# Attention maxima as a ninth row of Q, a norm in two halves, late butterflies, and expert gates spread by DMA in a four-layer kernel

## The chip, the cores and the metric

The kernel runs on one core of one Trainium2 chip. The metric is the device time of one execution in microseconds (us), lower is better. The core has five engines that run their own instruction streams and meet through semaphores: PE (matrix products), DVE (vector), ACT (scalar activations), POOL (GpSimd) and SP (which here only issues DMAs). DMAs are carried by 16 DMA engines.

## The reference

Four residual layers run one after the other over `x`, 16 sequences of 128 rows by 128 features, with a context of 120 rows per sequence. Cut to what matters here:

```python
# layer 1: 16-head attention, head size 8, on the context
attn = softmax(einsum('bhnd,bhmd->bhnm', q, k) * scale);  out = attn @ v;  out @ Wo.T + bo
# layer 2: mixture of 16 experts, every expert computed for every row
logits = xn @ wg + bg
vals, idx = top_k(logits, 4);  gates = softmax(vals)
gate_full = einsum('tke,tk->te', one_hot(idx, 16), gates)     # (rows, experts), zero but for four
h = einsum('th,ehd->etd', xn, w1) + b1
a = minimum(h[..., ::2], 7);  b = clip(h[..., 1::2], -7, 7)
y = einsum('eti,eih->eth', a * sigmoid(1.702 * a) * (b + 1), w2) + b2
t = einsum('eth,te->th', y, gate_full)
# layer 3: one-head attention on the context.  layer 4: x @ W_exp, two products of 9 butterfly
# stages around a gelu, @ W_con.  Before each layer a layernorm, after it x = x + tanh(g) * layer(x)
```

## The kernel before, in words

Everything is written by hand, one program per engine, and the order of each program is the order of the work. `NB` = 16 sequences are taken in `G` = 4 groups of `GB` = 4; a group has `GT` = 512 rows.

**Attention (layer 1).** Scores are computed twice for each sequence `b`: once with rows on partitions (L717), from which DVE takes the maximum over the context (`maxima`, L1078), and once transposed (L710), from which ACT takes the exponential. The maxima are turned by PE (`turn_max`, L725) and DVE adds them to a copy `qm` of the sequence's queries (`less_maxima`, L1084), rows of zeros and ones in `ks` and `qs` making the product subtract them. `phase(b, half)` on PE interleaves the second product of sequence `b` with the first of sequence `b + 2`; `values` (L736), `turn_heads` (L745), `turn_attn` (L752) and `project` (L756) finish a sequence one and two steps later. The heads' eight features are spread to partitions 0 to 7, 32 to 39, 64 to 71 and 96 to 103 by DMAs from SP, four per group of sequences for the keys (`stack_k`, L232) and four for the queries (`stack_q`, L238), each from 32 partitions to 8.

**Side work in that stage.** DVE also adds a bias to the residual rows (`biased_rows`, L1059), prepares the experts' biases, and copies out the matrices `pick_e` (`picks`, L1072). POOL splits the experts' first weights into two parts (L358, L359), then multiplies out 18 butterfly stages of three operations each (L327, L331, L335), whose coefficients it fetches from HBM, one row of 4 KB spread over 128 partitions per stage (L301).

**Mixture (layer 2), with layer 3 inside it.** For group `g` and expert `e`, PE computes two products of three matmuls each (`up`, L828 to L830), ACT two activations (L573, L577), and PE spreads the expert's gate over 128 partitions by a matmul (`gate`, L835): `gt` holds the gates as rows, in two parts, and `pick_e[:, e, :]` is a matrix that picks the rows of expert `e`. DVE multiplies the first activation with that gate, which it reads from PSUM (L1279), and clips the second (L1282), POOL multiplies the two (L400, `product`), and PE adds the expert's output to a bank (`down`, L843), `LAG` = 3 experts behind `up`. Layer 3 of the group before, and the router of the group after, are put between the experts at fixed places (`XT_AT`, `LG_AT` and so on).

**Layer 4** follows for all groups, with the last group of layer 3 inside it.

## Time and profile before

| What | us |
|---|---|
| Time, median of 2 runs (450.00 to 453.16) | 451.58 |
| The profiled execution's own time | 440.36 |
| Its span, first to last instruction | 438.6 |
| First and last start of the experts' first matmul, L828 | 161.7 and 372.0 |
| Busy: PE, DVE, POOL, ACT | 378.2, 263.0, 218.0, 198.5 |

Three stages can be told apart by the lines that run: the start and the attention up to 161.7 us, the mixture from there to 374 us, and the last layer to 438.6 us. A busy share is an average over stages, so each stage is read by itself; a wait is named by the instruction that ended it.

### The profile page before, as it was taken

The page shows a single profiled execution, that of the slowest core. Times are in us where ns is not written, and L with a number is a line of the kernel's source. Part 1 is how long each engine was busy: PE and PEld are TensorE (multiplying, and loading weights), DVE is VectorE, ACT ScalarE, POOL GpSimd, SP SyncE. Part 2 cuts the span into 40 slices and gives each one's busy share as a digit, 9 for nine tenths or more (in the row PEclk, how much of TensorE's full clock was granted, in tenths as well). Part 3 has the DMA queues.
Part 4 walks back from the last instruction along what each step waited for, and adds up shares of the span by engine and source line. Part 5 has one row for each costly group of instructions (what it writes and reads, how often), then busy time and mean ns, then how long its engine had stood idle before and what let it go on. Part 6 is the DMA issues. An engine that isn't in the chain of part 4 may idle for free.

```text
span 438.6 us, 7130 instructions
## 1 busy us (share of the span) xinstructions
PE 378.2 (86%) x2654; PEld 244.1 (56%) x2654; DVE 263.0 (60%) x690; ACT 198.5 (45%) x372; POOL 218.0 (50%) x205
## 2 busy tenths in 40 slices
PE   5587689768798987999999999999999999578774
PEld 3244567556576764565556555565555555235554
DVE  8762567885978246565478755786657734642501
ACT  2142035533554325457544475454854556135222
POOL 6879899889696212644435334354244534300000
PEclk9796658986997558999999999999999999978999
DMA  8844343735443000000000000000000000000001
GB/s 261 162 66 112 100 136 111 135 100 144 98 136 108 1 1 1 0 2 0 0 0 1 1 1 1 0 0 2 0 0 0 2 0 1 0 1 0 24 25 48
DMA packets 7425, 19.55 MB, mean 45 GB/s; under 512 B 1208, under 2 KB 2396, under 8 KB 7264
## 3 DMA queue, kind: packets, MB, share of 16 engines
q0 software_dynamic: 3168, 11.54, 9.2%
q1 hardware_dynamic: 3504, 6.56, 6.9%
q10 hardware_dynamic: 720, 1.01, 0.7%
q8 instruction: 21, 0.34, 0.3%
q14 instruction: 12, 0.10, 0.1%
HBM read 16.02 MB, written 1.05 MB: 39 GB/s over the span
## 4 chain that ended last, share of the span: by engine, by line
PE 67%; DVE 14%; ACT 6%; DMA 6%; issue 3%; SPq 3%; POOL 1%; ACTq 0%; DVEq 0%
PE bank L843 12%; PE bank L710 6%; PE bank L828 6%; PE bank L829 6%; PE bank L830 6%; PE bank L835 5%; PE bank L736 4%; PE bank L952 4%; PE bank L963 3%; DMA rings<-qt_row 3%; DMA rows<-in_rows 3%; PE bank L717 2%; DVE nt L1078 2%; SPq L238 2%; ACT x_sb L615 2%
## 5 line engine op out<-in xcount | busy, mean ns | idle before, releaser
L1279 DVE SCALAR_TENSOR_TENSOR rings<-rings,bank 128x512 f32<-128x512 f32 x64 | 43.8, 685 | 72.3 <-ACT rings L573 59.0
L400 POOL TENSOR_TENSOR rings<-rings 128x512 f32<-128x512 f32 x32 | 41.1, 1285 | 79.5 <-DVE rings L1282 71.0
L573 ACT ACTIVATE rings<-bank,b1c 128x512 f32<-128x512 f32 x64 | 44.1, 689 | 78.6 <-PE bank L830 78.3
L828 PE MATMUL bank<-xhl,w_hi 128*128 128x512 f32 x128 | 76.2, 595 | 0.0
L400 POOL TENSOR_TENSOR wide<-rings 128x512 f32<-128x512 f32 x32 | 41.9, 1308 | 47.7 <-DVE rings L1282 34.0
L1078 DVE TENSOR_REDUCE nt<-bank 128x4 f32<-128x480 f32 x64 | 40.0, 650 | 29.2 <-PE bank L717 29.2
L710 PE MATMUL bank<-rings,ks 32*120 32x128 f32 x512 | 47.3, 335 | 6.5 <-DVE nt L1078 5.2
L829 PE MATMUL bank<-xhl,w_lo 128*128 128x512 f32 x128 | 51.5, 402 | 0.0
L830 PE MATMUL bank<-xhl,w_hi 128*128 128x512 f32 x128 | 51.3, 400 | 0.0
L717 PE MATMUL bank<-ks,rings 32*128 32x120 f32 x512 | 45.3, 324 | 4.2 <-ACT qt_row L454 2.9
L710 PEld LDWEIGHTS bank<-rings,ks 32*120 32x120 f32 x512 | 40.2, 227 | 13.2 <-issue 10.4
L577 ACT ACTIVATE rings<-bank,b1c 128x512 f32<-128x512 f32 x64 | 44.0, 688 | 1.4 <-PE bank L830 0.6
L717 PEld LDWEIGHTS bank<-ks,rings 32*128 32x128 f32 x512 | 38.5, 224 | 6.8 <-ACT qt_row L454 3.7
L310 POOL TENSOR_TENSOR cs<-cs,minus_half 128x4 f32<-128x4 f32 (+4 forms) x9 | 16.2, 1798 | 39.7 <-DVE cs L1005 36.7
L828 PEld LDWEIGHTS bank<-xhl,w_hi 128*128 128x128 f32 x128 | 24.7, 193 | 18.1 <-issue 14.8
L843 PE MATMUL bank<-rings,x_sb 128*128 128x512 f32 x64 | 34.7, 626 | 0.0
L843 PE MATMUL bank<-wide,x_sb 128*128 128x512 f32 x64 | 34.5, 624 | 0.0
L829 PEld LDWEIGHTS bank<-xhl,w_lo 128*128 128x128 f32 x128 | 24.7, 193 | 17.2 <-issue 14.3
L835 PE MATMUL bank<-gt,pick_e 32*128 32x512 f32 x64 | 32.0, 503 | 0.7 <-ACT gt L519 0.7
L491 ACT ACTIVATE rings<-bank 120x512 f32<-120x512 f32 x32 | 17.4, 594 | 26.6 <-PE bank L710 26.6
L830 PEld LDWEIGHTS bank<-xhl,w_hi 128*128 128x128 f32 x128 | 24.6, 192 | 6.1
L1282 DVE TENSOR_SCALAR rings<-rings 128x512 f32<-128x512 f32 x64 | 27.6, 431 | 0.0
(188 smaller groups left out, 680.5 us busy)
## 6 DMA issues: line engine op xcount, KB each, us to landing
bw<-in_flies POOLq DMA_DIRECT2D x18, 512.0 KB, 4.1
bw<-in_L_ffn_w POOLq DMA_DIRECT2D x4, 512.0 KB, 5.8
x_sb<-in_x SPq DMA_DIRECT2D x4, 256.0 KB, 6.7
rings<-qt_row SPq DMA_DIRECT2D x16, 64.0 KB
x_sb<-in_L_ffn_w SPq DMA_DIRECT2D x1, 1024.0 KB, 4.8
out<-xr SPq DMA_DIRECT2D x4, 256.0 KB, 2.4
wide<-in_ctx ACTq DMA_DIRECT2D x4, 240.0 KB, 7.1
ks<-kt_row SPq DMA_DIRECT2D x16, 60.0 KB
```

The lines of the kernel that those rows point to most:

```text
L400: pool.tensor_tensor(es[e % len(es)], eq[:, e % 2, :], ec[:, e % 2, :], ALU.mult).then_inc(s["m_s"], 1)
L573: act.activation(esg[:, e % 2, :], SB[1 + e % 2][:, :], ACT.Gelu_apprx_sigmoid, bias=b1c[:, 0, e:e + 1]).then_inc(s["m_sg"], 1)
L577: act.activation(eb[:, e % 2, :], (SB[3], PK)[e % 2][:, :], ACT.Identity, bias=b1c[:, 1, e:e + 1]).then_inc(s["m_eb"], 1)
L710: mm = pe.matmul(turned_bank(b, gg)[0:M, r * P:(r + 1) * P], ks[32 * gg:32 * gg + 32, i, r, mc], qm[32 * gg:32 * gg + 32, b % 2, r, :], st ...
L717: mm = pe.matmul(score_bank(ahead, n)[:, r * M:(r + 1) * M], qs[rows32, ia, r, ta], ks[rows32, ia, r, ma], start=True, stop=True)
L828: pe.matmul(bk[:, :], w1_hi[:, e, branch, :], low(g), start=True, stop=False)
L829: pe.matmul(bk[:, :], w1_lo[:, e, branch, :], high(g), start=False, stop=False)
L830: pe.matmul(bk[:, :], w1_hi[:, e, branch, :], high(g), start=False, stop=True).then_inc(s[done], 1)
L835: pe.matmul(GBK[e % 2][:, :], pick_e[:, e, :], gt[:, :], start=True, stop=True).then_inc(s["m_gb"], 1)
L843: pe.matmul(Y[:, :], w2_sb[:, e, :], es[e % len(es)], start=False, stop=(e == E - 1), skip_group_check=True).then_inc(s["m_y"], 1)
L1078: dve.tensor_reduce(nt[:, OF[n], HD:HD + HR], score_bank(b, n)[:, 0:HR * M].rearrange("p (r m) -> p r m", r=HR), AX.X, ALU.max, negate=Tru ...
L1279: dve.scalar_tensor_tensor(eq[:, j, :], esg[:, j, :], GELU_LIMIT, (PQ, PO)[j][:, :], ALU.min, ALU.mult).then_inc(s["m_eq"], 1)
```

## The change: what it does

- **Gates.** `gate` on PE and `pick_e` are gone. ACT copies the turned gates of a group to `gt`, 16 rows of 512, and SP issues one DMA per expert and group, 64 in all, that reads row `e` of `gt` (one partition, 2 KB) 128 times and writes `gates[:, n % 4, :]`, 128 partitions of 2 KB (256 KB). Four such buffers are used in turn: a DMA waits for the product of four experts before. DVE reads the gate from there. The two banks that come free make the banks of `up` three deep (`HA`, `HB_`). The gates are no longer split in two parts.
- **Maxima.** `less_maxima` and `qm` are gone. The turned maxima, 16 rows of 128, are copied by ACT (`turned_max`) to `mxr`, and a DMA per sequence from SP (`stack_max`) puts them on partitions 8, 40, 72 and 104 of `qs`, the ninth row under each head group. The second product reads nine rows, the first eight.
- **Buffers for the stacks.** Queries and keys of all four groups have their own rows (`q_rows`, `k_rows`), so ACT no longer waits for a stack before it writes the next. `stack_q` of the first group is issued before `stack_k` of the second; the queries of groups 2 and 3 are computed after the first scores.
- **Elsewhere.** The bias rows and the expert bias go from DVE to POOL, ahead of the weight split. The last `LATE` = 4 of the 18 butterfly stages are put between POOL's products of the first group, one operation per expert. The norm of the mixture's input is made in two halves of 8 sequences in place of 12 and 4, and the first group's router starts one sequence earlier.

The core of the diff (left out: the same moves in the other engines' programs, which the list above tells):

```diff
             def stack_q(g):
                 for i in range(HG):
                     sp.dma_start(qs[32 * i:32 * i + HD, g % 2, :, :],
-                                 qt_row[32 * i:32 * i + 32, g % 2, :]
+                                 q_rows[g][32 * i:32 * i + 32, :]
                                  ).then_inc(s[f"qs_ld{g % 2}"], 16)
...
+            def stack_max(b):
+                sp.wait_ge(s["mxr_rdy"], b + 1)
+                sp.dma_start(qs[HD:P:32, (b // GB) % 2, :, b % GB * P:(b % GB + 1) * P], mxr[:, b % 2, :]
+                             ).then_inc(s[f"mx_ld{b % 2}"], 16)
+
+            for b in range(NB):
+                stack_max(b)
+                g = b // GB + 1
+                if b == 2:
+                    sp.wait_ge(s["xr_rdy"], G)
+                    sp.dma_start(w2_sb[:, :, :], a["L0_ffn_w2"]).then_inc(s["ld_w2"], 16)
+                if b % GB == 0 and 2 <= g < G:
+                    sp.wait_ge(s["kt_rdy"], g + 1)
+                    sp.wait_ge(s["st_mm"], (g - 1) * GB * HG)
+                    stack_k(g)
+                if b % GB == 1 and 2 <= g < G:
+                    sp.wait_ge(s["qt_rdy"], g + 1)
+                    stack_q(g)
+
+            for g in range(G):
+                for e in range(E):
+                    n = g * E + e
+                    if e == 0:
+                        sp.wait_ge(s["m_gt"], g + 1)
+                    need(sp, "m_eq", n + 1 - NG)
+                    sp.dma_start(gates[:, n % NG, :], gt[e:e + 1, g % 2, :].unsqueeze(1).to_broadcast([1, P, GT])
+                                 ).then_inc(s[f"m_gate{n % NG}"], 16)
...
+            for k in range(2 * STAGES - LATE):
+                for op in range(3):
+                    stage(k, op)
+                if k == STAGES:
+                    inverse_root(2, HALF, True)
...
                 for e in range(E):
                     product(g, e)
-                    if e == LAG - 1 and first(g):
-                        inverse_root(3, GB, True)
+                    if first(g) and e < 3 * LATE:
+                        stage(2 * STAGES - LATE + e // 3, e % 3)
...
+            def turned_max(b):
+                act.wait_ge(s["nt_turned"], b + 1)
+                need(act, f"mx_ld{b % 2}", 16 * (b // 2))
+                act.activation(mxr[:, b % 2, :], TP[0:HG * HR, 0:P], ACT.Copy).then_inc(s["mxr_rdy"], 1)
...
-                    pe.wait_ge(s["ntq_rdy"], b + 1)
+                    pe.wait_ge(s[f"mx_ld{b % 2}"], 16 * (b // 2 + 1))
...
-            def gate(g, e):
-
-                need(pe, "m_eq", g * E + e - 1)
-                pe.matmul(GBK[e % 2][:, :], pick_e[:, e, :], gt[:, :], start=True, stop=True).then_inc(s["m_gb"], 1)
...
                     dve.wait_ge(s["m_sg"], n)
-                    dve.wait_ge(s["m_gb"], n)
+                    dve.wait_ge(s[f"m_gate{(n - 1) % NG}"], 16 * ((n - 1) // NG + 1))
                     need(dve, "m_s", n - 2)
-                    dve.scalar_tensor_tensor(eq[:, j, :], esg[:, j, :], GELU_LIMIT, (PQ, PO)[j][:, :],
+                    dve.scalar_tensor_tensor(eq[:, j, :], esg[:, j, :], GELU_LIMIT, gates[:, (n - 1) % NG, :],
                                              ALU.min, ALU.mult).then_inc(s["m_eq"], 1)
```

What this does to the order of instructions is shown at three places. On PE in the mixture, one expert ahead of the change (`xhl` holds a group's input, `x_sb` the experts' second weights):

```order
L843 MATMUL bank<-wide,x_sb 128x512 [waits m_s]
L828 MATMUL bank<-xhl,w_hi 128x512 [waits m_sg]
L829 MATMUL bank<-xhl,w_lo 128x512
L830 MATMUL bank<-xhl,w_hi 128x512
L828 MATMUL bank<-xhl,w_hi 128x512 [waits m_eb]
L829 MATMUL bank<-xhl,w_lo 128x512
L830 MATMUL bank<-xhl,w_hi 128x512
L835 MATMUL bank<-gt,pick_e 128x512 [waits m_eq]
```

and the same expert with the change, where lines have other numbers:

```order
L883 MATMUL bank<-wide,x_sb 128x512 [waits m_s]
L872 MATMUL bank<-xhl,w_hi 128x512 [waits m_sg]
L873 MATMUL bank<-xhl,w_lo 128x512
L874 MATMUL bank<-xhl,w_hi 128x512
L872 MATMUL bank<-xhl,w_hi 128x512 [waits m_eb]
L873 MATMUL bank<-xhl,w_lo 128x512
L874 MATMUL bank<-xhl,w_hi 128x512
```

One matmul of the eight is gone, and with it PE's wait for the product of the expert before.

On SP, the end of the queue before the change (`rings` holds the stacked queries, `x_sb<-in_L_ffn_w` is the load of the experts' second weights):

```order
L232 DMA ks<-kt_row 8x4x480 x4
L238 DMA rings<-qt_row 8x4x512 x4
L262 DMA x_sb<-in_L_ffn_w 128x2048
L267 DMA out<-xr 128x512 x4
```

and with it, from the sixth sequence on:

```order
L263 DMA rings<-mxr 4x4x128 [waits mxr_rdy]
L244 DMA rings<-rings 8x4x512 [waits qt_rdy]
L244 DMA rings<-rings 8x4x512 x3
L263 DMA rings<-mxr 4x4x128 [waits mxr_rdy] x3
L238 DMA ks<-gates 8x4x480 [waits st_mm,kt_rdy]
L238 DMA ks<-gates 8x4x480 x3
L263 DMA rings<-mxr 4x4x128 [waits mxr_rdy]
...
L287 DMA gates<-gt 128x1x512 [waits m_gt]
L287 DMA gates<-gt 128x1x512 x3
L287 DMA gates<-gt 128x1x512 [waits m_eq] x12
```

The small DMAs of the maxima stand between the stacks, and the 64 DMAs of the gates behind them.

On POOL at the tenth butterfly stage (the first of the second product, which reads `wdn`), where the norm's inverse root now stands between two stages, with the change:

```order
L351 TENSOR_TENSOR bft<-bw,wdn 128x512 [waits bw_ld1]
L355 TENSOR_TENSOR bfx<-bw,wdn 128x512
L359 TENSOR_TENSOR bfly<-bft,bfx 128x512 [waits pool_own]
L325 DMA bw<-in_flies 128x1024 [waits pool_own]
L334 TENSOR_TENSOR cs<-cs,minus_half 128x2x8 [waits ln2_var]
L351 TENSOR_TENSOR bft<-bw,bfly 128x512 [waits bw_ld0]
```

Before the change that operation stood behind all 18 stages; POOL now waits for DVE's variances after the tenth.

## Rows read from the trace of the kernel before

**Rows 1.** The page: granted clock and DMA share in 40 slices of the span.

```profile
PEclk9796658986997558999999999999999999978999
DMA  8844343735443000000000000000000000000001
```

**Rows 2.** Timeline of PE within one expert: start, duration, what.

```profile
228.91 0.40 PE L830 MATMUL bank<-xhl,w_hi 128*128 128x512 f32 x1
229.24 0.50 PE L835 MATMUL bank<-gt,pick_e 32*128 32x512 f32 x1
```

**Rows 3.** The chain that ended last, in the mixture: start, duration, what.

```profile
225.81 1.05 PE bank L840 x2
226.86 1.06 PE bank L843 x2
229.74 1.06 PE bank L843 x2
...
279.98 1.05 PE bank L840 x2
```

**Rows 4.** Single lines: first and last start of L828 and of L1279, durations min/median/max.

```profile
L828 PE MATMUL bank<-xhl,w_hi x128: 393/597/802, 161.7 to 372.0; 128*128 128x512 f32 x128
...
L1279 DVE SCALAR_TENSOR_TENSOR rings<-rings,bank x64: 672/686/690, 170.5 to 373.4; 128x512 f32<-128x512 f32 x64
```

**Rows 5.** The same chain in the attention: values of three sequences, and the stacks.

```profile
24.00 0.67 SPq L238
...
29.00 6.25 DMA rings<-qt_row
...
59.41 1.86 PE bank L736 x32
...
119.09 1.08 PE bank L736 x32
124.00 1.08 PE bank L736 x32
...
158.08 1.97 PE bank L736 x32
```

**Rows 6.** Groups by line, shape kept apart: busy us, mean ns | idle before.

```profile
L1084 DVE TENSOR_TENSOR rings<-rings,bank 128x512 f32<-128x512 f32 x16 | 11.0, 687 | 5.7 <-PE bank L725 5.6
...
L1059 DVE TENSOR_TENSOR xr<-x_sb,rows 128x512 f32<-128x512 f32 x4 | 5.5, 1373 | 0.0
```

**Rows 7.** Timeline of PE in one undisturbed sequence: the maxima turned, the last matmuls.

```profile
118.51 0.33 PE L725 MATMUL bank<-ident,nt 128*128 128x128 f32 x1 [0.66 <-DVE nt L1078]
...
121.78 0.38 PE L745 MATMUL bank<-ident,ot 128*128 128x128 f32 x2
```

**Rows 8.** Single lines: POOL's butterfly operations and products.

```profile
L327 POOL TENSOR_TENSOR bft<-bw,bfly x17: 1257/1276/1592, 49.2 to 133.4; 128x512 f32<-128x512 f32 x17
...
L400 POOL TENSOR_TENSOR rings<-rings x32: 1270/1286/1301, 171.7 to 368.8; 128x512 f32<-128x512 f32 x32
```

**Rows 9.** DMA issues: size, median us from issue to landing (none where it lacks).

```profile
bw<-in_flies POOLq DMA_DIRECT2D x18, 512.0 KB, 4.1
...
rings<-qt_row SPq DMA_DIRECT2D x16, 64.0 KB
out<-xr SPq DMA_DIRECT2D x4, 256.0 KB, 2.4
```

**Rows 10.** Windows: busy us by engine, granted clock, DMA share, GB/s.

```profile
8.00:9.00 1.00, 1.00 (x4) 0.80 (x3) 1.00 (x6) 0.66 (x1) 0.27 (x1) 1.00 1.05 402
...
24.00:25.20 1.20, 0.51 (x2) 0.30 (x2) 1.20 (x4) 0.60 (x1) 1.04 (x4) 1.00 0.00 0
...
28.00:29.00 1.00, 1.00 (x6) 0.87 (x5) 0.19 (x1) 0.76 (x3) 0.10 (x1) 1.00 0.52 51
```

**Rows 11.** Single lines: two DVE operations that read two tensors of SBUF.

```profile
L1218 DVE SCALAR_TENSOR_TENSOR xr<-wide,tg,xr x4: 751/1344/1354, 227.1 to 382.7; 128x512 f32<-128x512 f32 x4
...
L1335 DVE TENSOR_TENSOR xr<-xr,bcd x4: 681/684/685, 389.2 to 414.9; 128x512 f32<-128x512 f32 x4
```

More of the change, by code:

```diff
@@ L85, in flamingo_layers @@
         which = sb("which", [P, 32])
-        pick_e = sb("pick_e", [32, E, P], F32R)
+        NG = 4
+        gates = sb("gates", [P, NG, GT])
         NW = 7
@@ L372, in _, with stage @@
             pool.wait_ge(s["ld_ffn"], 16 * 2)
-            for k in range(2 * STAGES):
+            def stage(k, op):
                 n = NQ + k
-                fetched(n)
                 w, down = bw[:, n % 2, :], k >= STAGES
@@ L585, in mixture @@
                         high_t(g + 1)
-                    if e == CX_AT and first(g):
+                    if e == E - 2 and first(g):
                         turned_down()
@@ L715, in phase @@
                             n = 2 * half + j
-                            rows32 = slice(32 * OF[n], 32 * OF[n] + 32)
-                            mm = pe.matmul(score_bank(ahead, n)[:, r * M:(r + 1) * M], qs[rows32, ia, r, ta],
-                                           ks[rows32, ia, r, ma], start=True, stop=True)
+                            eight = slice(32 * OF[n], 32 * OF[n] + HD)
+                            mm = pe.matmul(score_bank(ahead, n)[:, r * M:(r + 1) * M], qs[eight, ia, r, ta],
+                                           ks[eight, ia, r, ma], start=True, stop=True)
                             if r == HR - 1:
@@ L779, in turn_gates @@
                 for u in range(GB):
-                    mm = pe.transpose((SB[0] if first(g) else TP)[0:2 * E, u * P:(u + 1) * P], ghl[:, u, :], ident[:, :])
+                    mm = pe.transpose((SB[0] if first(g) else TP)[0:E, u * P:(u + 1) * P], gf[:, u, :], ident[:, :])
                 mm.then_inc(s["m_g_turned"], 1)
+            both_values(2)
             phase(-2, 0)
+            queries(2)
+            turn_rows0(3)
+            queries(3)
+            pe.wait_ge(s["us_rdy"], 1)
+            pe.wait_ge(s["qt_rdy"], G)
+            pe.matmul(bank[2][:, 0:HC], ubs[:, 1, :], ident[0:HC, 0:HC], start=True, stop=True).then_inc(s["ub_turned"], 1)
             keys(3)
+            pe.wait_ge(s["ub_rdy"], 1)
             phase(-2, 1)
@@ L911, in mixture @@
                         logits(g + 1)
-                    if e == CX_AT and first(g):
+                    if e == E - 2 and first(g):
                         turn_down()
```

237 lines of the change are left out of this document (100 added, 137 removed).

## Prediction

> **What bounds the kernel now.** I read the page first [rows 1]. A slice is 11 us: the first 15 slices hold the start and the attention, the next 19 the mixture, the last 6 layer 4. In the mixture the clock stands at full speed (2.4 GHz) and the DMA row at zero: a stage bound by engines, with idle transfer hardware. In the attention the clock falls to 5 to 8 tenths in several slices, after stretches in which PE waited, so each wait there is paid for again by matmuls at 1.2 GHz.
>
> The chain of waits says what binds within the mixture: it steps from one L843 to the next, 2.88 us per plain expert, and from one group's L840 to the next in 54.17 us, 3.39 us per expert with layer 3 and the router between [rows 3]. That is PE's own queue. Its last piece per expert is the gate, L835, which starts 0.33 us after the matmul before it and lasts 0.50 us [rows 2]. The mixture runs from 161.7 us to DVE's last gated product, started at 373.4 us; 438.6 - 373.4 = 65.2 us follow it [rows 4].
>
> In the attention the chain shows an undisturbed pitch of 124.00 - 119.09 = 4.91 us per sequence, where the 15 pitches from 59.41 to 158.08 us took 98.7 us, 6.58 each [rows 5]. So 25 us of that stage are waits and slow clock. Earlier, eight issues from 24.00 us on and the landing at 29.00 + 6.25 = 35.25 us hold up the queries of the third group.
>
> **The gates by DMA: the term that decides.** Taken off PE: 64 gate matmuls at 0.33 to 0.50 us [rows 2], I take 0.43, so 27 us (21 to 32). Put in their place: 64 DMAs of 256 KB, each of which reads one row of 2 KB, in one partition, 128 times. DVE waits for each; behind DVE's product wait POOL's product, PE's `down`, and through the activation's ring ACT and at last `up`. Four buffers hide latency, not rate: the next DMA of a buffer is issued when a product is done, so if one gate costs p to transfer, the stage runs at max(p, the engines' pitch) per expert.
>
> The price of p isn't in the trace, since nothing there reads one partition many times. The nearest rows are of two kinds:
> - The butterfly coefficients are one row spread over 128 partitions, 512 KB in 4.1 us from issue to landing [rows 9], but their row lies in HBM. If the source is not a limit, 256 KB take at most half of that, 2.1 us, and less in a stream: in the window 8 to 9 us 402 GB/s were moved [rows 10], which is 0.65 us per gate. This is the lower end, and hidden.
> - The stacks move within SBUF, from the same queue, with the same pieces of 2 KB, and they touch few partitions on one side, the destination. Eight of 64 KB are issued from 24.00 us, none of their bytes move before 25.20 us, and the last lands at 35.25 us [rows 5, 9, 10]: 524,288 bytes in 10.05 us, 52 GB/s. In the window 28 to 29 us, with nothing else in flight, it is 51 GB/s at a DMA share of 0.52 [rows 10], half of the engines in use, and these at a quarter of what engines reach at 8 to 9 us (402 / 16 / 1.05 = 24 GB/s each). So it isn't the DMA engines: eight partitions of SBUF take about 52 GB/s, twice the rate of one engine.
>
> A gate leans on one partition, on the side that is read. If one partition could give all that eight could take, p = 262,144 / 52,200 = 5.0 us; if an eighth, 40 us. I take a half, 26 GB/s, because the eight behave like two entrances of one engine's rate each, and one partition can lie behind only one: p = 10.0 us. That reading is as fast as writing there, and no faster, is my assumption.
>
> The Trainium skill's page "SBUF — State Buffer", section "Door 1: The DMA port swizzle", states that a port of 27.2 GB/s serves groups of four neighbouring partitions (0 to 3 and 32 to 35 share one). By that rule the stacks' eight partitions are two ports, 54 GB/s, and the trace's 51 to 52 agrees; a gate would take 9.6 us as an estimate, and the 64 of them 617 us.
>
> Sum for the stage: 64 x 10.0 = 640 us, from the first issue to the last landing, plus 1.2 us before the first bytes move [rows 10]. PE has then 2.5 us of work in 10, and everything else in the mixture is hidden under the transfers.
>
> **The attention.** Taken off DVE: 16 `less_maxima`, 11.0 us, and four bias rows, 5.5 us [rows 6], besides `pick_e` and small copies. In exchange each sequence's maxima take a way of four steps: turned by PE (0.33 us), copied by ACT (0.3 us, an estimate: under half of the 0.69 us that L1084 took for four times the columns, [rows 6]), issued by SP (0.67 us, as L238 in [rows 5]), landed. From the start of the turn at 118.51 us to the end of the sequence's last matmuls at 121.78 + 0.38 us there are 3.65 us [rows 7]. The way costs 0.33 + 0.3 + about 2.4 us (the fastest landing shown, [rows 9]) = 3.0 us: hidden, with little left. At 4.1 us, the coefficients' landing, it would be 1.1 us late, 17 us over 16 sequences; at under 2.4 nothing changes. SP's queue is passed too: `stack_k` and `stack_q` of two groups, four issues of 0.67 us and some 5 us of transfer each, stand ahead of a sequence's maxima four times, and the load of the second expert weights once; I charge 1.5 us each, 8 us. What is gained is the 25 us of waits and, at the start, up to 5 us in which ACT no longer waits for stacks: 30 - 8 = 22 us. The bounds are 5 us (the ways all late) and 30.
>
> POOL could take this back: its first split of weights now stands behind four bias adds (1.37 us each at DVE, 5.5 us) and a wait for DVE. The butterflies began at 49.2 us and the last stage at 133.4 us [rows 8], 84.2 / 17 = 4.95 us per stage; the 14 that stay ahead end near 49.2 + 5.5 + 14 x 4.95 = 124 us. The mixture then starts at 161.7 - 22 = 140 us, POOL in time. The inverse root is due two sequences before the end of the attention and stands behind ten stages, at 104 us: in time too.
>
> Edits with one answer: the halved norm and the earlier router bring the gates to their first use some 5 us earlier, which the slow transfers make worthless; the gates unsplit save a few DVE copies beside PE; the late butterflies cost POOL 12 x 1.28 us in the first group [rows 8], hidden under 10 us per expert.
>
> **Sum.** 140 us to the mixture, 3 us to the first gates' issue, 1.2 + 640 for the gates, 65.2 after the last: a span of 849 us. The profiled execution's time is 1.8 us above its span, and the median of the runs 11.2 us above that: 862 us. I see a slower clock in layer 4, after a PE that idles, as a few us more and leave it out.
>
> **The rivals.**
> - *One partition read is no limit* (on the other side: faster). For it: the coefficients' 4.1 us, the same shape of DMA but for the source; and that the stacks' rate was measured on writes. Against it: 51 GB/s with half of the engines in use, in SBUF. The gates would then hide behind the engines, with PE's pitch at 2.88 - 0.43 = 2.45 us: 438.6 - 22 - 27 = 390 us. DVE may stand in the way: L1279 read its gate from PSUM and took 672 to 690 ns each time, but operations that read two SBUF tensors took 681 to 685 ns with POOL at rest (L1335) and up to 1354 ns beside it (L1218) [rows 4, 11]. L1279 becomes such a one. If DVE's 0.69 and POOL's 1.29 us [rows 4, 8] must take turns, 1.98 us of a 2.45 us pitch are bound, and a product can come up to 0.65 us later (1344 - 690 ns); I let a third of that reach PE, 0 to 0.2 us per expert, up to 13 us. With POOL's late stages and the gates' latency at each group's start some 5 us in all: a span of 395, a time of 408 us (386 to 432). The same page's section "Who interferes with whom" states that a DVE instruction with two SBUF inputs contends with a GpSimd one that reads SBUF; L1218 and L1335 agree. This rival holds as long as a gate takes under some 2.9 us.
> - *One partition gives all of the 52 GB/s* (slower by less). For it: all eight stacks run at one rate though they write four different sets of partitions, so the limit may lie in the path. 64 x 5.0 = 321 us: 140 + 3 + 1 + 321 + 65 = 530, a time of 543 us. The point from which the change loses: 451.6 - 13 - 140 - 4 - 65 = 229 us for 64 gates, 3.6 us each, 73 GB/s from one partition.
>
> **How the numbers follow.** Forecast, gates at about 26 GB/s: 0.55, with its own range of 740 (32 GB/s) to 930 (24 GB/s, one engine's rate). The free read: 0.39, nearly all of it faster. All of the 52: 0.06. The two large cases lie on both sides of 451.6, so the range has to reach from one to the other: 388 to 930, which leaves out the slowest prices (an eighth of 52) and the best of the free read. Faster by over 2% 0.38, slower 0.60, within 2% (about what a measurement of this kernel can tell from no change) 0.02. The predicted time is 862 us.
>
> **What would show it.** In the profile after: the DMA row no longer zero in the mixture but busy, at 25 to 30 GB/s; DVE's gated product waiting for a DMA of `gates`, near 7 us per expert; PE's share in those slices at a quarter with a low clock; the chain made of gates' DMAs. If instead the chain still steps through `down` on PE, the free read holds, and the gated product's mean shows whether DVE and POOL take turns. In the attention: no chain piece of bias rows, pitches near 5 us, and the second product's wait for its maxima short; the free read would be wrong about the attention if that wait exceeds 1 us per sequence.

## The result and the profile after

The changed kernel takes **797.41 us** (median of 11 runs, 794.29 to 803.99) where the kernel before took 446.06 us in the same comparison: a ratio of 1.8127, 95% interval 1.8046 to 1.8209. Some executions of a kernel fall into a slower state, and ratios here compare the others alone (437 to 442 us for the kernel before), so a ratio is not the quotient of two medians. The forecast was 862 us, slower, with the gates' DMAs as the reason. The profiled execution took 798.14 us with a span of 796.3.

The page of the changed kernel: granted clock and DMA share in 40 slices of 19.9 us, what the 16 DMA engines moved in each, the gates' row of the DMA issues (count, size, median us from issue to landing), and the chain's shares by engine.

```profile
PEclk9955555557656766756586776657766567575889
DMA  7444431107998989888898888989889888894000
GB/s 197 80 145 130 109 100 55 56 1 24 27 56 50 36 38 27 32 32 29 35 28 34 31 32 33 27 36 27 33 37 27 34 27 34 36 27 16 0 18 36
...
DMA 58%; PE 22%; issue 10%; DVE 5%; ACT 3%; SPq 1%; POOL 0%; ACTq 0%; DVEq 0%
...
gates<-gt SPq DMA_DIRECT2D x64, 256.0 KB, 28.5
```

In [rows 1] the DMA row was zero through the mixture; here it is 8 or 9 tenths from the eleventh slice to the 36th, and yet only 27 to 56 GB/s move there. The chain, which in [rows 3] stepped from one matmul of PE to the next, is made of DMAs. The DMA engines are busy and slow, as if each transfer waited at one of its ends; the experiments below ask which.

The first expert, the issues of the gates and the gated product of the changed kernel (first and last start; below the last row, what DVE waited for):

```profile
L872 PE MATMUL bank<-xhl,w_hi x128: 392/628/1415, 176.7 to 704.2; 128*128 128x512 f32 x128
...
L287 SPq DMA_DIRECT2D gates<-gt x64: 556/8074/9891, 180.8 to 702.3; - x64
...
L1277 DVE SCALAR_TENSOR_TENSOR rings<-rings,gates x64: 681/692/694, 192.9 to 729.4; 128x512 f32<-128x512 f32 x64
its engine sat idle before it (us, times) until:
  issue: 273.6, 43
  DMA gates<-gt: 138.7, 20
```

In [rows 4] the gated products ran from 170.5 to 373.4 us, 202.9 / 63 = 3.22 us per expert. Here they take 729.4 - 192.9 = 536.5 us, **8.52 us per gate**, 262,144 bytes in 8.52 us or 30.8 GB/s. DVE stood idle before them for 412 of these us, much of it put down to "issue"; since the steps keep to the pace of the transfers, I read that too as waiting for a gate. What follows the last product is 796.3 - 729.4 = 66.9 us.

**Surprise: the attention lost too.** The mixture's first expert starts at 176.7 us, not at the 140 forecast, nor at the 161.7 of [rows 4]. The chain of the changed kernel in the attention (start, duration, what) shows an even step, and it is long:

```profile
75.94 1.87 PE bank L775 x32
83.70 1.86 PE bank L775 x32
```

The steps are 7.75 us for most of the stage, and the values take 1.87 us where the undisturbed ones of [rows 5] took 1.08. Windows in that stretch (columns as in [rows 10]: PE's busy time comes first, the granted clock is the third number from the end), first the kernel before, then the changed one:

```profile
70.00:80.00 10.00, 9.17 (x207) 7.33 (x207) 8.21 (x19) 6.19 (x17) 9.21 (x9) 1.00 0.43 134
80.00:90.00 10.00, 7.24 (x171) 5.62 (x169) 8.36 (x19) 5.14 (x14) 7.92 (x9) 1.00 0.77 138
```

```profile
70.00:80.00 10.00, 10.00 (x139) 8.04 (x135) 3.54 (x8) 3.91 (x11) 8.97 (x10) 0.50 0.53 139
80.00:90.00 10.00, 10.00 (x128) 7.84 (x126) 5.42 (x13) 4.63 (x13) 7.35 (x8) 0.50 0.52 99
```

In these windows PE waited before and ran at 2.4 GHz; now it never waits, is busy 10.00 us of 10, and runs at 1.2 GHz. The idle time is gone, filled by matmuls that take longer, and the stage is slower.

### The profile page after: what moved, and what is told of

It is laid out like the page before. It is cut to its first block, busy times and chain, and to the rows that moved or that the text cites. A ratio compares the mean times of both kernels' runs of the same rounds, so it can differ in the third digit from the quotient of the medians.

```text
span 796.3 us, 7072 instructions
## 1 busy us (share of the span) xinstructions
PE 460.7 (58%) x2590; PEld 300.5 (38%) x2590; DVE 240.2 (30%) x650; ACT 196.3 (25%) x388; POOL 216.7 (27%) x208
## 4 chain that ended last, share of the span: by engine, by line
DMA 58%; PE 22%; issue 10%; DVE 5%; ACT 3%; SPq 1%; POOL 0%; ACTq 0%; DVEq 0%
DMA gates<-gt 55%; PE bank L749 7%; PE bank L775 4%; PE bank L990 3%; PE bank L1001 2%; DMA rows<-in_rows 2%; PE bank L795 1%; PE bank L756 1%; ACT rings L625 1%; ACT x_sb L664 1%; DVE rings L1277 1%; PE bank L791 1%; DMA rings<-mxr 1%; PE bank L784 1%; DMA rings<-qt_row 1%
## 5 line engine op out<-in xcount | busy, mean ns | idle before, releaser
L1277 DVE SCALAR_TENSOR_TENSOR rings<-rings,gates 128x512 f32<-128x512 f32 x64 | 44.3, 692 | 412.3 <-issue 273.6
L625 ACT ACTIVATE rings<-bank,cols 128x512 f32<-128x512 f32 x64 | 44.0, 687 | 374.0 <-DVE rings L1277 363.4
L872 PE MATMUL bank<-xhl,w_hi 128*128 128x512 f32 x128 | 104.7, 818 | 0.0
L883 PE MATMUL bank<-rings,x_sb 128*128 128x512 f32 x64 | 57.5, 998 | 57.6 <-POOL rings L439 57.6
L749 PE MATMUL bank<-rings,ks 9*120 9x128 f32 x512 | 66.2, 434 | 2.9 <-DVE nt L1091 1.9
L756 PE MATMUL bank<-ks,rings 8*128 8x120 f32 x512 | 62.9, 417 | 2.0 <-DMA rings<-qt_row 1.5
L874 PE MATMUL bank<-xhl,w_hi 128*128 128x512 f32 x128 | 62.5, 489 | 0.0
L749 PEld LDWEIGHTS bank<-rings,ks 9*120 9x120 f32 x512 | 56.5, 313 | 12.0 <-issue 10.4
L756 PEld LDWEIGHTS bank<-ks,rings 8*128 8x128 f32 x512 | 54.2, 306 | 3.6 <-issue 2.9
L872 PEld LDWEIGHTS bank<-xhl,w_hi 128*128 128x128 f32 x128 | 34.4, 269 | 29.4 <-issue 24.6
L629 ACT ACTIVATE rings<-bank,b1c 128x512 f32<-128x512 f32 x64 | 43.6, 681 | 0.7 <-PE bank L874 0.6
L874 PEld LDWEIGHTS bank<-xhl,w_hi 128*128 128x128 f32 x128 | 32.9, 257 | 9.0
## 6 DMA issues: line engine op xcount, KB each, us to landing
gates<-gt SPq DMA_DIRECT2D x64, 256.0 KB, 28.5
```

What stands on the lines that cost most here:

```text
L625: act.activation(esg[:, e % 2, :], HA[n % 3][:, :], ACT.Gelu_apprx_sigmoid, bias=b1_in[:, 0, e:e + 1]).then_inc(s["m_sg"], 1)
L629: act.activation(eb[:, e % 2, :], HB_[n % 3][:, :], ACT.Identity, bias=b1c[:, e:e + 1]).then_inc(s["m_eb"], 1)
L749: mm = pe.matmul(turned_bank(b, gg)[0:M, r * P:(r + 1) * P], ks[32 * gg:32 * gg + HD + 1, i, r, mc], qs[32 * gg:32 * gg + HD + 1, i, r, tc ...
L756: mm = pe.matmul(score_bank(ahead, n)[:, r * M:(r + 1) * M], qs[eight, ia, r, ta], ks[eight, ia, r, ma], start=True, stop=True)
L872: pe.matmul(bk[:, :], w1_hi[:, e, branch, :], low(g), start=True, stop=False)
L874: pe.matmul(bk[:, :], w1_hi[:, e, branch, :], high(g), start=False, stop=True).then_inc(s[done], 1)
```

## The experiments

Two questions were open: what sets the rate of the gates, and what keeps the clock low. Each kernel was compared with the kernel before on its own chip; where a new kernel's time stands without a ratio, it was executed once. An expectation below that says "the values' turn" means the first product of the scores: the two matmuls whose rows were cut or widened are the two products of the scores, L717 (8 or 32 rows) and L710 (9, 12 or 32).

### The clock: rows cut in the kernel before

```diff
-                            mm = pe.matmul(turned_bank(b, gg)[...], ks[32 * gg:32 * gg + 32, i, r, mc],
-                                           qm[32 * gg:32 * gg + 32, b % 2, r, :], ...)
+                            mm = pe.matmul(turned_bank(b, gg)[...], ks[32 * gg:32 * gg + HD + HR, i, r, mc],
+                                           qm[32 * gg:32 * gg + HD + HR, b % 2, r, :], ...)
-                            rows32 = slice(32 * OF[n], 32 * OF[n] + 32)
+                            rows32 = slice(32 * OF[n], 32 * OF[n] + HD)
```

> The kernel before, with only the rows of two attention products cut as in the change: the second product of the scores reads 12 rows of each head group in place of 32, the values' turn 8 in place of 32. The rows cut off hold zeros, so the result is the same, and no wait changes. Theory (few rows keep the clock low): the granted clock of the attention falls to 0.50 nearly throughout, the values' matmuls take 1.9 us per sequence in place of 1.08, the mixture's first L828 moves from 161.7 to 172 to 180 us and the time grows by 10 to 18 us. Rival (the clock follows the pattern of waits, which is unchanged here): L828 at 160 to 164 us, time within 2 us of before.

Measured: 473.09 us against 440.99, ratio 1.0714 (1.0636 to 1.0791). Its first expert and a window of its attention:

```profile
L828 PE MATMUL bank<-xhl,w_hi x128: 392/565/1415, 184.8 to 398.3; 128*128 128x512 f32 x128
...
80.00:90.00 10.00, 10.00 (x139) 7.87 (x139) 5.75 (x14) 3.77 (x10) 8.09 (x8) 0.50 0.72 126
```

Nothing else was touched: the same matmuls, waits and data, since what was cut held zeros. The clock stays at 0.50 in all windows of 10 us from 50 to 180 us, and the mixture starts 23.1 us later and the time grows by 32 us, both more than the 10 to 18 us of the theory. The rival falls.

### The clock: 32 rows in the changed kernel

```diff
-                            mm = pe.matmul(turned_bank(b, gg)[...], ks[32 * gg:32 * gg + HD + 1, i, r, mc],
-                                           qs[32 * gg:32 * gg + HD + 1, i, r, tc], ...)
+                            mm = pe.matmul(turned_bank(b, gg)[...], ks[32 * gg:32 * gg + 32, i, r, mc],
+                                           qs[32 * gg:32 * gg + 32, i, r, tc], ...)
-                            eight = slice(32 * OF[n], 32 * OF[n] + HD)
+                            eight = slice(32 * OF[n], 32 * OF[n] + 32)
+            pool.memset(qs[:, :, :, :], 0.0).then_inc(s["qs_zero"], 1)
```

> The changed kernel with 32 rows again in the second product of the scores and in the values' turn, where it has 9 and 8 (the added rows of the queries are set to zero once by POOL, those of the values are zero already; in the keys' rows of the same place nothing that the softmax would see is added). Gates stay slow. Theory (few rows keep the clock low): the granted clock of the attention rises from 0.50 to 0.8 or more, the pitch falls from 7.75 us to 5 to 5.5 us, the first expert L872 moves from 176.7 to 135 to 150 us, the time from 797 to 757 to 772 us. Rival (the order of the changed kernel itself, a PE that never waits, is what the low clock goes with): clock 0.50, L872 at 176 us, 797 us.

Measured: 769.7 us. First expert and windows:

```profile
L874 PE MATMUL bank<-xhl,w_hi x128: 392/628/1415, 150.4 to 678.5; 128*128 128x512 f32 x128
...
80.00:90.00 10.00, 8.59 (x204) 6.90 (x204) 6.69 (x16) 6.04 (x18) 8.90 (x9) 1.00 0.46 138
...
110.00:120.00 10.00, 8.63 (x200) 6.91 (x204) 6.87 (x17) 6.30 (x18) 9.60 (x7) 1.00 0.33 102
```

The attention gives back 176.7 - 150.4 = 26.3 us, and the clock is 1.00 while PE waits 1.4 us in 10. So rows, not waits, held the clock down. The time is as the theory had it, the first expert just outside its 135 to 150; the pitch is 4.91 us in undisturbed sequences but 6.1 on average, where it gave 5 to 5.5. What is left of the attention's gain is 161.7 - 150.4 = 11 us.

These 11 us are not saved waits. From 45 us to the first expert (PE's busy time and the clock), the kernel before and this one, and then this one's wait for the maxima's DMAs (us, times, longest):

```profile
45.00:161.70 116.70, 96.37 (x1604) 76.50 (x1600) 76.32 (x171) 49.27 (x127) 87.11 (x82) 0.76 0.36 98
```

```profile
45.00:150.40 105.40, 83.07 (x1583) 66.13 (x1581) 56.99 (x154) 51.16 (x143) 77.39 (x73) 0.86 0.42 112
...
PE bank L751 <- DMA rings<-mxr: 8.4, 5, 3.7
```

PE stood idle for 20.3 us before and for 22.3 now; what is shorter is its busy time, at a higher clock. Between 45 and 150 us it waited 15.5 us for DVE's maxima before, and waits 7.1 us for them and 8.4 for the DMAs that carry them now.

### The gates: two DMAs under way in place of four

```diff
-                    need(sp, "m_eq", n + 1 - NG)
+                    need(sp, "m_eq", n + 1 - 2)
```

> The changed kernel with two gate DMAs under way in place of four: each waits for the product of two experts before. Theory (a rate is the limit): the pitch stays near 8.5 us per gate, the landing after issue falls from 28.5 to about 15 to 18 us, time 795 to 830 us. Rival (a latency of 28.5 us per DMA is the limit, of which four overlap): 14 to 15.5 us per gate, time about 1150 to 1250 us.

Measured: 829.14 us. Its gated product and the gates' row of its DMA issues:

```profile
L1277 DVE SCALAR_TENSOR_TENSOR rings<-rings,gates x64: 691/692/694, 195.2 to 757.3; 128x512 f32<-128x512 f32 x64
...
gates<-gt SPq DMA_DIRECT2D x64, 256.0 KB, 18.4
```

8.92 us per gate, and the landing falls from 28.5 to 18.4 us, as the theory had it but for 0.4 us: a rate, not a latency.

### The gates: 60 of the 64 left out

```diff
-                    need(sp, "m_eq", n + 1 - NG)
-                    sp.dma_start(gates[:, n % NG, :], ...)
+                    if n < NG:
+                        sp.dma_start(gates[:, n % NG, :], ...)
```

> The changed kernel with the first four gate DMAs alone; the other 60 are left out, so the experts of all groups are weighted with four rows of gates. What is left is the change without its transfers. Theory (the transfers alone make the mixture slow): span 796 less 60 times 8.52 us plus the engines' own pitch, near 50 us per group: a time of 425 to 460 us, with the first expert at 176 us as in the changed kernel. Rival (something else in the new order, such as POOL's late stages or the deeper banks, costs a good part): over 480 us.

Measured: 481.8 us, above the theory's 460 and at the rival's 480. The gated products run from 193.1 to 412.6 us, 3.48 us per expert, no faster than the 3.22 before (the four gates that are left come at their old rate; from the fourth product on it is 3.18). The transfers carry the loss of the mixture; but without them, and without the gate matmuls on PE, nothing is won either. The next kernel goes into that.

### The gates: eight copies, four partitions apart

```diff
-                    sp.dma_start(gates[:, n % NG, :], gt[e:e + 1, g % 2, :].unsqueeze(1).to_broadcast([1, P, GT])
+                    at = 32 * (e // 4) + e % 4
+                    sp.dma_start(gates[:, n % NG, :], gt[at:at + 29:4, g % 2, :].unsqueeze(1).to_broadcast([8, 16, GT])
```

> The changed kernel, with each gate row kept eight times, in partitions four apart, so that a gate's DMA reads eight partitions 16 times each in place of one partition 128 times. Size and number of the DMAs and of their 2 KB pieces stay. Theory (the partition that is read is the limit, 30.8 GB/s): eight of them give 100 GB/s or more, a gate takes 1.1 to 2.6 us, hidden behind the engines; the groups take 48 to 54 us each and the time is 430 to 465 us. Rival (what limits is the DMA itself: 128 pieces written from one queue, or the broadcast form, wherever they are read): 8.5 us per gate and 797 us still.

Measured: 462.40 us against 440.99, ratio 1.0502 (1.0463 to 1.0542). (`gf` and `gt` hold eight copies of each gate, and the second bias is spread to the same 128 rows.) Where the source lies decides 797 - 462 = 335 us. The gated products now take 186.3 to 393.7 us, 3.29 us each, so the gates are hidden, and yet the mixture is as long as before. Groups of this kernel by line (busy us, mean ns), the gated product and DVE's clip behind it:

```profile
L1281 DVE SCALAR_TENSOR_TENSOR rings<-rings,gates 128x512 f32<-128x512 f32 x64 | 54.9, 858 | 39.1 <-ACT rings L626 31.1 <-issue 5.1 <-DMA gates<-gt 1.4
L1284 DVE TENSOR_SCALAR rings<-rings 128x512 f32<-128x512 f32 x64 | 45.0, 704 | 0.7 <-ACT rings L630 0.7
```

Before they took 685 ns (the median of 686 is in [rows 4]) and 431:

```profile
L1282 DVE TENSOR_SCALAR rings<-rings 128x512 f32<-128x512 f32 x64 | 27.6, 431 | 0.0
```

Its timeline in the first group, DVE and then POOL, shows who is in the way:

```profile
203.38 1.76 DVE L1281 SCALAR_TENSOR_TENSOR rings<-rings,gates 128x512 f32<-128x512 f32 x1
205.06 1.51 DVE L1284 TENSOR_SCALAR rings<-rings 128x512 f32<-128x512 f32 x1
206.49 1.76 DVE L1281 SCALAR_TENSOR_TENSOR rings<-rings,gates 128x512 f32<-128x512 f32 x1
```

```profile
203.13 1.46 POOL L356 TENSOR_TENSOR bfx<-bw,bfly 128x512 f32<-128x512 f32 x1
204.55 1.74 POOL L440 TENSOR_TENSOR rings<-rings 128x512 f32<-128x512 f32 x1
206.24 1.46 POOL L360 TENSOR_TENSOR bfly<-bft,bfx 128x512 f32<-128x512 f32 x1
```

The two engines alternate: 204.55 us POOL, 205.06 DVE, 206.24 POOL, 206.49 DVE, and an operation of 0.69 us takes 1.76, one of 0.43 takes 1.51. In all DVE is busy (54.9 + 45.0) - 71.4 = 28.5 us longer with these two operations than before (43.8 and 27.6 us). The DMAs' traffic is not the cause: with 60 of them left out the product took 878 ns.

Read by group, from one group's first product to the next, that sum is not the whole account. 17.5 of the 28.5 us fall into the first group, where the late butterflies run beside the products: DVE is busy there for 49.2 of 54.2 us, and the group takes 8.0 us longer than before. In the second and third DVE is not full (43.7 of 55.3 us and 41.3 of 54.3), and these groups took 54.2 and 53.9 us before. There PE, relieved of 16 matmuls, waits once in each, 7.4 and 6.9 us, at the end of a run of small DVE operations, the norms of layer 3 and the router; 16 gate matmuls at 0.43 to 0.50 us are 7 to 8 us. The second group of this kernel, and then of the kernel before:

```profile
PE bank L906 <- DVE gw L1128: 7.4, 1, 7.4
```

```profile
PE bank L865 <- DVE gw L1121: 0.8, 1, 0.8
```

Only the last group is shorter, 43.6 us for 48.7. So DVE takes back what PE was relieved of, in the first group by sharing with POOL, in the next two by that run. What fast gates give without the late butterflies, or with the run placed earlier, was not tried.

### The gates: which partitions

Four kernels differ only in the slice of `gt` that a DMA reads, and where the copies of a row lie:

```diff
 one_apart:     gt[8 * e:8 * e + 1]      128 reads of one partition, consecutive experts eight apart
 spread4_near:  gt[8 * e:8 * e + 4]      32 reads of each of four neighbours
 eight_near:    gt[8 * e:8 * e + 8]      16 reads of each of eight neighbours
 spread4_apart: gt[at:at + 13:4]         32 reads of each of four, four apart
```

> Four copies of each gate row in partitions four apart (e, e + 4, e + 8, e + 12 within a quarter), 32 reads of each. Theory A (a group of four neighbouring partitions is what gives 30.8 GB/s): four such groups are read, 123 GB/s, 2.1 us per gate, near the engines' pitch: time 460 to 480 us. Theory B (the single partition is what gives 30.8 GB/s): the same 2.1 us, 460 to 480 us.

> Four copies of each gate row in four neighbouring partitions (8e to 8e + 3), 32 reads of each. Theory A (a group of four neighbouring partitions gives 30.8 GB/s): no gain over one copy, 8.5 us per gate, 790 to 805 us. Theory B (the single partition gives 30.8 GB/s): four give 123 GB/s, the same 460 to 480 us as with the four copies apart.

> One copy of each gate row, as in the changed kernel, but expert e's in partition 8e in place of e, so that the DMAs that follow one another read partitions eight apart. With four copies in neighbouring partitions (8e to 8e + 3) the pitch was 4.96 us per gate, 52.8 GB/s. Theory (the limit belongs to the place that one DMA reads, one partition 30.8 GB/s, a neighbourhood of four 52.8): the pitch stays 8.5 us, time about 800 us. Rival (the limit belongs to a neighbourhood of four partitions, 30.8 GB/s, and DMAs that overlap draw on two neighbourhoods when consecutive experts are apart): a pitch of 4.5 to 6 us here too, with one copy, time 540 to 640 us.

> Eight copies of each gate row in eight neighbouring partitions, 8e to 8e + 7, 16 reads of each. Theory (52.8 GB/s belong to a neighbourhood of four partitions): eight read two of those, about 100 GB/s, 2.5 us per gate, hidden behind the engines: 460 to 475 us. Rival (eight neighbouring partitions together give the 52 GB/s at which the stacks were written into eight such): 5.0 us per gate, 575 to 595 us.

Measured, with the pitch from the first and last start of the gated product:

| Kernel | Time, us | Products, us | Pitch, us | GB/s |
|---|---|---|---|---|
| changed kernel | 797.41 | 192.9 to 729.4 | 8.52 | 30.8 |
| one_apart | 566.4 | 191.8 to 494.6 | 4.81 | 54.5 |
| spread4_near | 584.76 | 200.4 to 512.9 | 4.96 | 52.8 |
| eight_near | 489.49 | 189.0 to 422.6 | 3.71 | 70.7 |
| spread4_apart | 466.37 | 187.2 to 399.8 | 3.37 | 77.8 |

(GB/s is 262,144 bytes over the pitch; where engines set the pitch, in the last two at least in part, it is no limit of the transfer.) Four copies among neighbours came between the theories A and B, and that was the reason for one_apart: *one* copy, placed so that the next DMA reads elsewhere, is as fast as four neighbouring ones. What made both faster than the changed kernel is that consecutive DMAs read different neighbourhoods, groups of four neighbouring partitions, and overlap. In the changed kernel itself the same shows in the starts of the gated products:

```profile
293.50 0.69 DVE L1277 SCALAR_TENSOR_TENSOR rings<-rings,gates 128x512 f32<-128x512 f32 x1 [3.94 <-issue]
303.23 0.69 DVE L1277 SCALAR_TENSOR_TENSOR rings<-rings,gates 128x512 f32<-128x512 f32 x1 [5.73 <-DMA gates<-gt]
312.84 0.69 DVE L1277 SCALAR_TENSOR_TENSOR rings<-rings,gates 128x512 f32<-128x512 f32 x1 [7.00 <-DMA gates<-gt]
322.62 0.69 DVE L1277 SCALAR_TENSOR_TENSOR rings<-rings,gates 128x512 f32<-128x512 f32 x1 [8.75 <-issue]
325.48 0.69 DVE L1277 SCALAR_TENSOR_TENSOR rings<-rings,gates 128x512 f32<-128x512 f32 x1 [1.83 <-issue]
```

Steps of 9.73, 9.61 and 9.78 us, then one of 2.86: experts 4k to 4k + 3 share a neighbourhood, and the step to the last of each four is short. Of the 63 steps these 16 take 4.7 us on average, the other 47 9.8 (9.0 to 10.3). Windows of the changed kernel early in its mixture (one neighbourhood in reach) and at the short step, then of one_apart in mid-mixture (DMA share and GB/s stand last):

```profile
206.00:208.00 2.00, 2.00 (x5) 1.12 (x4) 0.00 (x0) 0.00 (x0) 0.32 (x1) 0.50 0.93 28
...
322.00:324.00 2.00, 0.00 (x0) 0.00 (x0) 1.03 (x2) 0.59 (x2) 0.22 (x1) 0.78 0.77 66
```

```profile
300.00:320.00 20.00, 12.30 (x41) 8.27 (x42) 11.54 (x34) 6.65 (x10) 6.30 (x5) 0.74 0.87 56
```

At the short step the rate rises to 66 GB/s, over twice what one neighbourhood gives: the next four experts' neighbourhood is then read as well (that it begins while the last four are being finished is my reading of the rate).

So 27 to 28 GB/s, and 56: one neighbourhood, and two. Why two at a time and not more, with about three DMAs under way (15.6 us from issue to landing at a pitch of 4.81 in one_apart), no run shows.

For eight_near neither the theory (2.5 us) nor the rival (5.0) came out. A pitch mixes transfers, their overlap and the engines; what a DMA draws is seen at the start of the mixture, while the first gates are awaited. Windows of spread4_near, of eight_near and of spread4_apart there:

```profile
194.00:196.00 2.00, 0.00 (x0) 0.00 (x0) 0.00 (x0) 0.00 (x0) 0.00 (x0) 1.00 0.24 25
```

```profile
184.00:186.00 2.00, 2.00 (x11) 1.59 (x10) 1.05 (x9) 1.75 (x4) 0.00 (x0) 1.00 0.48 49
```

```profile
184.00:186.00 2.00, 2.00 (x10) 1.59 (x10) 1.65 (x10) 1.99 (x5) 0.00 (x0) 1.00 0.26 100
```

Four neighbours give 25 GB/s, no more than one partition; eight neighbours, two neighbourhoods, 49; four partitions in four neighbourhoods 100, with as small a share of the DMA engines busy as for the four neighbours (four DMA engines at the 24 GB/s each that the window 8 to 9 us of [rows 10] gives would reach no more). So the rate goes by the number of neighbourhoods read, not by partitions, copies or DMA engines: theory A had the unit right and missed the overlap. Eight neighbourhoods (after_spread8) gave 138 to 140 from 186 to 192 us, so something else limits there; what, was not asked.

### Both repairs, and PE's gates with the new attention

The first kernel joins the edits of after_spread8 and after_rows32. The second keeps the new attention with 32 rows and goes back to PE's gates (two parts, two banks per branch), the late butterflies staying where the change put them:

```diff
+            def gate(g, e):
+                need(pe, "m_eq", g * E + e - 1)
+                pe.matmul(GBK[e % 2][:, :], pick_e[:, e:e + 1].to_broadcast([32, P]), gt[:, g % 2, :], ...)
...
-                    dve.scalar_tensor_tensor(eq[:, j, :], esg[:, j, :], GELU_LIMIT, gates[:, (n - 1) % NG, :],
+                    dve.scalar_tensor_tensor(eq[:, j, :], esg[:, j, :], GELU_LIMIT, GBK[j][:, :],
```

> The changed kernel with both repairs: eight copies of each gate row and 32 rows in both products of the attention. Theory (the two losses are independent): 462 less 27 to 42 us, so 420 to 435 us, faster than the kernel before by 2 to 6 per cent. Rival (what the attention gains is lost to POOL, whose splits and butterflies are then late, or to DVE and POOL taking turns in the first group): 440 us or more.

> The attention of the changed kernel with 32 rows in its products, and the gates as in the kernel before: spread by a matmul of PE into PSUM, in two parts, and two banks per branch of the first product (the matrix that picks an expert's rows is read from 16 columns by repeating one of them, in place of being written out). Theory (the attention alone is worth what the start of the mixture moves, 161.7 to 150 to 155 us; gates by DMA, once fast, gain nothing over PE's): 428 to 436 us, the same as or a little less than the 434 of the kernel with eight copies and 32 rows. Rival (PE's gates cost the 27 us that the sum gave them, so the kernel with eight copies is ahead by some 10 us or more): 444 us or more.

Measured: spread8_rows32 434.24 us against 441.60, ratio 0.9838 (0.9793 to 0.9884); pe_gates_rows32 433.46 against 449.03, ratio 0.9736 (0.9626 to 0.9846). Both are faster than the kernel before, by 1.2 to 2.1 and by 1.5 to 3.7 per cent, and their intervals meet, so that neither is shown to be ahead of the other. The second is as its theory had it, the first at the slow end of its own (420 to 435 us). Gates by DMA, even once they are hidden, gain nothing over gates by PE here. First expert of pe_gates_rows32, and the same two groups of DVE as above:

```profile
L867 PE MATMUL bank<-xhl,w_hi x128: 392/500/798, 148.1 to 358.9; 128*128 128x512 f32 x128
...
L1286 DVE SCALAR_TENSOR_TENSOR rings<-rings,bank 128x512 f32<-128x512 f32 x64 | 43.7, 683 | 55.5 <-ACT rings L619 38.0 <-PE bank L873 14.4 <-POOL rings L433 2.5
...
L1289 DVE TENSOR_SCALAR rings<-rings 128x512 f32<-128x512 f32 x64 | 34.8, 544 | 0.0
```

With the gate read from PSUM, beside the same late butterflies, the product is back at 683 ns, and the clip at 544, between the two. From first to last L867 it is 358.9 - 148.1 = 210.8 us, as before (372.0 - 161.7 = 210.3).

### The maxima issued by ACT

```diff
                 act.activation(mxr[:, b % 2, :], TP[0:HG * HR, 0:P], ACT.Copy).then_inc(s["mxr_rdy"], 1)
+                act.wait_ge(s["mxr_rdy"], b + 1)
+                act.dma_start(qs[HD:P:32, (b // GB) % 2, :, b % GB * P:(b % GB + 1) * P], mxr[:, b % 2, :]
+                              ).then_inc(s[f"mx_ld{b % 2}"], 16)
```

> The kernel with the gates by PE and 32 rows in the attention's products, but with the DMA of each sequence's maxima issued by ACT, right behind its copy of the turned maxima, in place of SP, where stacks stand ahead of some. In the run with SP's queue the chain held several pieces 'DMA rings<-mxr' of 3.0 to 5.1 us and one behind four stacks, and PE waited 9.3 us in all for them. Theory (SP's queue is part of what the attention still loses): the chain shows no stacks ahead of the maxima, PE's wait for them falls to under 4 us, the first L828-like matmul of the mixture moves from 148.1 to 140 to 145 us and the ratio to before from 0.974 to 0.95 to 0.965. Rival (the way of the maxima itself, 3 us and more from the copy to the landing, is what is late, whoever issues it): wait of 8 us or more, start at 147 us or later, ratio 0.97 to 0.98.

Measured: 438.37 us against 445.32, ratio 0.9886 (0.9787 to 0.9986). PE still waits for the maxima, and the chain still holds their way (waits: us, times, longest; then two pairs of the chain):

```profile
PE bank L741 <- DMA rings<-mxr: 7.7, 5, 2.6
```

```profile
68.01 0.28 ACT mxr L528
68.31 3.21 DMA rings<-mxr
73.01 0.28 ACT mxr L528
73.31 5.65 DMA rings<-mxr
```

7.7 us where SP's queue gave 9.3, not under 4: the theory falls. The rival comes nearer, though its numbers do not all hold: the wait is just under its 8 us, the start later than its 147, the ratio above its 0.97 to 0.98. In the chain the transfer takes 3.2 to 5.7 us when ACT issues it and 3.0 to 5.1 when SP does. The first expert starts at 157.0 us; from 140 to 156 us this run's clock was 0.50 where pe_gates_rows32 had 0.84 from 140 to 148. Why the last sequences fall to the low clock in one and not in the other stays open.

## Why the prediction was right, and where it was wrong

**The gates decide: right, and the unit was right.** A transfer that reads one partition 128 times took 9.8 us on average (9.0 to 10.3) where it had its neighbourhood to itself, 27 GB/s; the forecast was 10.0 us and 26 GB/s, half of the 52 at which the stacks were written. The step to a half, that eight neighbours lie behind two entrances and one partition behind only one, held too (49 GB/s for eight neighbours, 25 for four), and so did the assumption that reading is as fast as writing there and no faster. That an entrance gives what one DMA engine reached elsewhere was an analogy that no run tests. The Trainium skill's page "SBUF — State Buffer", section "Door 1: The DMA port swizzle", puts each group of four neighbouring partitions on one port of 27.2 GB/s; the windows at 27 to 28 and 55 to 56 GB/s agree, and so does one copy being worth as much as four neighbours.

**The sum: a term too large.** It took 64 gates one after the other at 10.0 us. The last of each four comes 4.7 us after the one before it in place of 9.8, while the next neighbourhood is read, which makes the mean 8.52 us: from the first issue at 180.8 us to the last product 548.6 us passed, against 1.2 + 640. That is 92.6 us less, 82 of them the overlap. What follows the last product was 66.9 us, forecast 65.2. The last term, 11.2 us from the profiled execution to the median, came from two executions of the kernel before and was 0.7 us the other way here.

**The attention: the step that failed.** It read the low clock of [rows 1] as the price of waits ("each wait there is paid for again by matmuls at 1.2 GHz") and so charged nothing for the cut from 32 rows to 9 and 8, which the change's own description names. In the changed kernel PE's idle time is gone, but only because slower matmuls fill it: the clock stood at 0.50 and the mixture started 36.7 us later than the 140 forecast. Of these, 26.3 us are the rows (176.7 to 150.4); the other 10 are that the gain with 32 rows is 11 us and not 22. The waits to be saved came back in another place: PE waited as long as before, 8.4 us of it for the maxima's DMAs, which the sum had hidden. It gave the transfer 2.4 us, 3.0 with the turn and the copy, under 3.65; the transfer alone took 3.0 to 5.7 us in the chains of the last two kernels. The queue on SP, charged with 8 us, is not the main reason: with the DMAs moved to ACT the wait fell only from 9.3 to 7.7 us.

**The errors cancel in part**: 92.6 us too much for the gates and 12 for the median, 37 too little for the start. The total was 8% high; that it was no further off is luck, the forecast was better than its parts.

**The rivals.** "All of the 52" is met by one_apart and spread4_near in rate (54.5 and 52.8 GB/s), but by two neighbourhoods, not by one partition. The free read did not come; the kernels that free the read test the rest of it, and there it was wrong as well. Its PE pitch of 2.45 us needed a DVE that keeps up, and up to 13 us of DVE and POOL taking turns were to reach PE. In after_spread8 DVE's two operations took 28.5 us longer, and with the waits for DVE's run of small operations the 27 us of gate matmuls were used up: 3.29 us per product, 3.22 before. In the changed kernel itself this can't be seen (L1277 took 692 ns throughout), because POOL and DVE both wait.

**POOL in time, edits with one answer**: POOL's share of the changed kernel's chain is 0%, as forecast. The late butterflies were to hide under 10 us per expert, and did; beside fast gates they do not hide, as the timeline of after_spread8 shows (L356 is one of them).

## What to carry to other kernels

Before a DMA spreads one row over 128 partitions, find what its source can give: one partition of SBUF and its three neighbours gave 27 GB/s together, so a row that is read 128 times has to lie in several neighbourhoods, and consecutive DMAs should read different ones. A step taken off the bounding engine is a gain only if what replaces it does not load the next one: PSUM as the second operand kept DVE's product at 683 ns beside POOL, SBUF did not (858). And when a change narrows matmuls, look at the granted clock, not at PE's busy share: a PE that never waited at 1.2 GHz lost to one that waited at 2.4.

## What the runs showed of the hardware

- **Rows and the clock.** With 8 and 9 or 12 rows in the two products of the scores the granted clock stayed at 0.50 through an attention in which, from 60 to 170 us, PE was busy 8.4 to 10.00 us of every 10; with 32 rows in the changed kernel, the added ones zeros, it was 0.66 to 1.00 between 60 and 140 us. The Trainium skill's page "TensorE: Matmul & The Clock Gate", section "What's actually happening", says that the clock is set by how busy PE has been recently; the busy share of these windows does not tell it here, as PE ran at 0.50 when busy 10.00 us of 10 and at 1.00 when busy 8.59. Whether rows of the array, or something that goes with them, is what counts was not separated; and the kernel before falls to 0.50 itself with 32 rows, from 50 to 60 us and from 140 to 160 us, when no first product is left to run ahead.
- **Neighbourhoods of SBUF.** Reading is limited like writing: 25 to 28 GB/s for one, 49 to 56 for two (51 to 52 where the stacks were written), 100 for four, 138 to 140 for eight. The DMA share was 0.93 at 28 GB/s and 0.87 at 56, so busy DMA engines show nothing of their rate.
- **Few pieces on one side, few DMA engines.** DMAs from four partitions kept about a quarter of the DMA engines busy (share 0.24 to 0.27), from eight a half (0.48 in eight_near, 0.52 with the stacks in [rows 10]), from one broadcast partition nearly all (0.87 to 0.93 in the windows shown).
- **DVE and POOL.** A one-input operation suffered too: L1284, which reads one SBUF tensor, took up to 4.47 us (mean 704 ns; before 431, at most 1.19 us) beside POOL's products and butterflies. With the product's gate back in PSUM the same operation took 544 ns beside the same butterflies.
